# Value products in four steps of a head group, and packed weights split one expert behind their load

## The chip, the cores and the metric

The kernel runs on one NeuronCore of a Trainium2 chip. The metric is the device time of one execution in microseconds: the median of three runs of the kernel before is 1239.41 us (1238.57 to 1241.34).

## The reference

Two fused transformer-like layers over 4096 tokens of width 256 (8 batches of 512). The change lies in layer 0:

```
xn = layernorm(x)
x  = x + attention(xn) + moe(xn)          # layer 0
# attention, 16 heads of 16: softmax(causal(q k^T / 4)) v, then @ Wout + bout
# moe: softmax router over 8 experts, top 2 of (score + gate_b);
#   expert(t) = silu((t w1 + b1) * (t w3 + b3)) w2 + b2, inner width 352
#   sum of the two chosen experts by their scores, plus one shared expert
xn = layernorm(x)
x  = x + gated_scan(xn) + moe2(xn)        # layer 1
```

All values are float32. The kernel keeps that precision by writing a matrix as a 16-bit high part and a 16-bit low part and making each product from three matmuls: high by high, high by low, low by high (`three_products`, L181 to L183).

## The kernel before

**Attention** (`mix_phase`). Each engine has a written-out program, and all of them walk the same steps. A batch has 16 heads, a head 3 steps, so a batch has 48 steps (`at`) and a head group of 4 heads has 12 (`i`, 0 to 11); there are 32 groups. In each step TensorE (PE) issues, in this order: transposed scores of the next head for the exponentials (`scores_k`, L1070 or L1073 and L1074), one unit of untransposed scores of a later group with its causal mask (`scores_q`, L1055, L1058), which VectorE (DVE) reduces to row maxima (L826), and then whatever a table of step numbers puts there. `scores_q` has two banks, so a unit waits until the maxima two units earlier are done. By step number in the batch, and so differently in the four groups of one batch, come transposes of x (steps 1 and 3), the q, k and v products of the next batch (7 and 27, 9 and 30, 33 and 37), transposes and products of the attention's output (14 and 17, 21 and 25) and router logits (39).

`values` (L1091) multiplies exponentials by v for the group before. It takes the causal triangle in key blocks k = 0 to 3 of 512, 384, 256 and 128 columns. Its operands are float32, which runs in two passes, and four heads stand side by side in column tiles of 128x32; all other products of the stage use the whole 128x128 array. The table `AT_VALUES` says which key blocks are issued in which step of a group. Behind k = 2, the last of them, PE signals `pv_done`; ScalarE (ACT) waits for it ahead of the exponentials of a new group's first head (L592) and ahead of the copy of the product in step 11 (L607). The last group's values come after the loop, all in one place.

**Experts** (`experts_phase`). Tiles of 256 tokens: 11 of the shared expert (the head tiles 0 to 10), then 8 routed experts in a runtime loop (37 routed tiles here), then 5 more shared tiles (the tail). A tile's result y has one buffer: DVE's `total_y` (L1707) waits until the y of the tile before is stored. The sync engine (SP) issues nearly all loads and stores on one queue, in the order of its program: in head tile i the load of a part of the packed weights, the tokens of tile i + 3, then at tile 1 the biases and weights of expert 1 and at tile 5 the weights of expert 2, and last the store of tile i - 1 and the rows x1 of tile i + 1. At a change of expert e (`new_expert`) SP loads the biases of e + 1 and the weights of e + 2, and the store of the first tile's y follows.

**Packed weights.** Layer 1's weights lie in one array of 128 rows, cut into 12 parts of 684 columns (342 KB each). A part is loaded in every head tile (two in the last); ACT writes the high halves (`pack_hi`, L1623) and DVE the low halves (`pack_lo`, L1754) of one part in each head tile from 1 to 10, and of two in the first two tail tiles. Nothing reads them before layer 1.

Of the kernel before, what the change touches and what calls it, by code (L numbers as in the profile page):

```python
# [95 lines left out]
AT_MAX = {0: (0, 1), 1: (2, 3)}  # L96
AT_SHARED = (3, 5, 8, 10)
AT_LAST_T, AT_NUMBERS, AT_SLOTS = 40, 14, (26, 28, 30, 32)
AT_VALUES, AT_COPY, AT_TURN, AT_DIVIDE = {5: (0, 3), 8: (1, 2)}, 11, 1, 2


class Carried:
# [1202 lines left out]
def experts_phase(nc, w, dram, consts, route, packed, front, carried):  # L1305
# [6 lines left out]
    with ExitStack() as ctx:  # L1312
# [105 lines left out]
        def _(sp):  # L1418
            def row(t, e):
                return t[e] if isinstance(e, int) else t[bass.ds(e, 1)].rearrange("a m n -> (a m) n")  # L1420

            def load_weights(e, u):

                sp.dma_start(w13_32[:, u, :, :], row(w["w13"], e).rearrange("(c p) n -> p c n", p=P)).then_inc(e_loaded.sem, 16)
                sp.dma_start(w2_32[:, u, 0:2, :], row(w["w2"], e)[0:2 * P, :].rearrange("(m p) n -> p m n", p=P)).then_inc(e_loaded.sem, 16)
                sp.dma_start(w2_32[0:HT[2][1], u, 2, :], row(w["w2"], e)[2 * P:H0, :]).then_inc(e_loaded.sem, 16)

            def load_biases(e, u):

                sp.dma_start(b13[:, u, :], row(w["b13"], e)).then_inc(b_loaded.sem, 16)  # L1430
                for half in range(HALF):
                    if is_int(e, 0):
                        of = dram["x1"][(HEAD_TILES - 1) * ETOK + half * P:(HEAD_TILES - 1) * ETOK + (half + 1) * P, :]
                    else:
                        of = row(w["b2"], e)[0].partition_broadcast(P)
                    sp.dma_start(b2[:, u, half, :], of).then_inc(b_loaded.sem, 16)
# [6 lines left out]
            def new_expert(e, u):  # L1443

                if is_int(e, 0):
                    return
                if is_int(e, E + 1):
                    return
                load_biases(e + 1, 1 - u)
                sp.wait_ge(e_loaded.sem, e_loaded.at(e))  # L1450
                sp.nop(nofuse=True)
                sp.wait_ge(e_hi.sem, e_hi.at(e - 1))
                sp.wait_ge(e_lo.sem, e_lo.at(e - 1))
                sp.nop(nofuse=True)
                load_weights(e + 2, u)
# [13 lines left out]
            def load_pack(n):  # L1469
                if not is_int(n, 0):  # L1470
                    sp.wait_ge(pack_loaded.sem, pack_loaded.at(n - 1))
                cols = bass.ds(n * PACK_PART, PACK_PART)
                sp.dma_start(pack32[:, cols], w["pack"][:, cols]).then_inc(pack_loaded.sem, 16)

            def tile(i, u, before, stage, to_split=None):
                if stage == ROUTED:
                    store(i, dram["y_routed"], i - HEAD_TILES)
                    return
                if stage not in (HEAD, TURN):
                    if stage == 1:  # L1480
                        load_turned(HEAD_TILES + 3, HEAD_TILES + 4, i)
                    store(i, dram["y"], HEAD_TILES + stage)
                    if stage + 2 < TAIL_TILES:
                        load_x1(stage + 2, HEAD_TILES + stage + 2)
                    return
                load_pack(i)
                load_turned(i + 3, i + 3 + (i + 3) // HEAD_TILES, i)
                if is_int(i, 1):
                    sp.wait_ge(b_loaded.sem, b_loaded.at(0))
                    load_biases(1, 1)  # L1490
                    load_weights(1, 1)
                if is_int(i, 5):
                    sp.wait_ge(e_loaded.sem, e_loaded.at(0))
                    load_weights(2, 0)
                if before is not None:
                    store(i - 1, dram["y"], i - 1)
                    if i + 1 < HEAD_TILES - 1:
                        load_x1(i + 1, i + 1)
                if is_int(i, HEAD_TILES - 1):
                    load_pack(PACK_PARTS - 1)  # L1500

            def last(e, u, first):
                if is_int(e, 0):
# [79 lines left out]
        def _(act):  # L1583
# [41 lines left out]
            def tile(i, u, before, stage, to_split=None):  # L1625
                bias = carried.bias[:, :] if stage in (HEAD, TURN) else b13[:, u, :]
                if not is_int(i, 0):
                    bias1(i, bias, 0)
                bias1(i, bias, 1)
                if to_split is not None:  # L1630
                    split_in(to_split, 1 - u, 0, i)
                if next_routed(i, stage):
                    x_part(i + 1)
                bias1(i, bias, 2)
                if stage == TAIL_TILES - 1:
                    first_normalise()
                for m in range(HM):
                    hidden(i, m)
                if stage in (HEAD, TURN) and not is_int(i, 0):
                    pack_part(i - 1)  # L1640
                elif stage in range(2):
                    pack_part(HEAD_TILES - 1 + stage)

            def first_normalise():
                act.wait_ge(front.rstd_s.sem, front.rstd_s.at(0))
# [12 lines left out]

            def after_first(e, u, first):
                split_in(e + 1, 1 - u, 1, first)  # L1660

            def last(e, u, first):
                split_out(e + 1, 1 - u, first)
# [4 lines left out]
        def _(dve):  # L1668
# [54 lines left out]
            def tile(i, u, before, stage, to_split=None):  # L1723
                bias = carried.bias[:, :] if stage in (HEAD, TURN) else b13[:, u, :]
                if not is_int(i, 0):
                    gated(i, bias, 0)
                gated(i, bias, 1)
                if to_split is not None:
                    split_in(to_split, 1 - u, 0, i)
                if next_routed(i, stage):  # L1730
                    x_part(i + 1)
                gated(i, bias, 2)
                for m in range(HM):
                    hidden_lo(i, m)
                if before is not None:
                    total_before(i, before, stage)
                if stage == HEAD and i < PLACED_BY_DVE // PLACED_A_TILE:
                    place(i)
                if stage in (HEAD, TURN) and not is_int(i, 0):
                    pack_part(i - 1)  # L1740
                elif stage in range(2):
                    pack_part(HEAD_TILES - 1 + stage)
                elif stage == TAIL_TILES - 3:
                    first_sums(0)
                    first_sums(1)
                elif stage == TAIL_TILES - 2:
                    first_sums(2)
                    first_sums(3)
                    first_statistics()
# [46 lines left out]

            def after_first(e, u, first):
                split_in(e + 1, 1 - u, 1, first)

            def last(e, u, first):  # L1800
                split_out(e + 1, 1 - u, first)
# [100 lines left out]
for _name, _shape in (("wz", (DC, D)), ("wh", (DC, D)), ("fc1", (DC, LAT)), ("gate", (DC, E)), ("up", (DC, UP)),  # L1902
                      ("w1", (E, INTER)), ("w2", (E, LAT)), ("wg", (DC, D)), ("down", (UP // P, D)), ("fc2", (1, D))):
    PACK[_name] = (_at, _shape)
    _at += _shape[0] * _shape[1]
PACK_PARTS = HEAD_TILES + 1
PACK_PART = -(-_at // PACK_PARTS)
PACKED = PACK_PARTS * PACK_PART

# [727 lines left out]
```

## Time and profile before

| | |
|---|---|
| median of three runs | 1239.41 us (1238.57 to 1241.34) |
| profiled execution | 1239.6 us |
| its span | 1237.8 us |
| PE busy | 1126.3 us, 91% of the span |
| DVE busy | 894.8 us, 72% |
| ACT busy | 674.8 us, 55% |
| POOL busy | 528.3 us, 43% |
| attention, the full pipeline | 63 to 447 us |
| shared head tiles, from tile 0 on | 455 to 516 us |
| routed experts | 536 to 786 us |
| tail tiles | 786 to 821 us |
| layer 1 | 821 to 1238 us |

The span runs from the first to the last instruction that the profile shows; the 1.8 us around it belong to the run's time. Times in rows count from the span's start. A matmul's duration is drawn longer than the distance at which the next one follows it, so gaps of PE are read from start to start.

### The profile page before, as it was taken

The numbers are of one execution on the slowest core, as the hardware profiler recorded it, in microseconds if no ns is written. First come the engines' busy times: TensorE is split into PE (matmuls) and PEld (weight loads), VectorE is DVE, ScalarE is ACT, GpSimd is POOL, SyncE is SP. The second block draws the span as 40 slices with busy tenths as digits, with TensorE's granted clock in tenths as the row PEclk, the third lists the DMA queues.
The fourth block names the chain that finished last, engine by engine and source line by source line (L and its number), as shares of the span: only waits on it lengthen the run. The fifth ranks groups of instructions, "written<-read, shape, count | busy, mean of one in ns | idle before, by whom it ended". The sixth has DMA issues, their size and how long they took to land. (4 is left out here: it accounts for less than half of the span.)

```text
span 1237.8 us, 26768 instructions
## 1 busy us (share of the span) xinstructions
PE 1126.3 (91%) x8899; PEld 748.4 (60%) x8931; DVE 894.8 (72%) x2220; ACT 674.8 (55%) x1464; POOL 528.3 (43%) x743
## 2 busy tenths in 40 slices
PE   6799999999999888989999999979898898988998
PEld 3345555555555467879998888745364554635555
DVE  5878788887887857866666667658667585765866
ACT  2356556565565565566666666536445363553653
POOL 6443333433332349253443444225272543636324
PEclk9799999999999999999999999979998998999999
DMA  6457435534445127652424544422223131341212
GB/s 168 103 87 213 95 86 106 103 76 97 88 90 98 46 80 216 205 180 90 123 81 120 158 125 126 140 86 87 88 75 113 34 102 41 104 128 34 85 34 70
DMA packets 105044, 129.36 MB, mean 105 GB/s; under 512 B 14976, under 2 KB 92736, under 8 KB 103936
## 3 DMA queue, kind: packets, MB, share of 16 engines
q1 hardware_dynamic: 93712, 109.08, 33.3%
q0 software_dynamic: 6912, 18.88, 5.3%
q10 hardware_dynamic: 4336, 0.34, 0.3%
q8 instruction: 46, 0.75, 0.3%
q14 instruction: 38, 0.31, 0.1%
HBM read 84.70 MB, written 43.38 MB: 103 GB/s over the span
## 5 line engine op out<-in xcount | busy, mean ns | idle before, releaser
L594 ACT ACTIVATE p<-bank 128x384 f32<-128x384 f32 (+1 forms) x384 | 191.7, 531 | 185.9 <-PE bank L1070 135.8
L826 DVE TENSOR_REDUCE neg_max<-bank 128x1 f16<-128x384 f32 (+3 forms) x352 | 219.5, 640 | 65.3 <-PE bank L1058 57.3
L511 POOL TENSOR_SCALAR_AFFINE_SELECT p<-p 128x256 f32<-128x256 f32 x256 | 104.9, 414 | 233.8 <-ACT p L594 233.1
L1055 PE MATMUL bank<-k_stack,q_stack 96*128 96x384 f16 (+3 forms) x512 | 132.6, 311 | 22.1 <-DVE neg_max L826 13.4
L2121 POOL TENSOR_TENSOR up_lo<-up_sq,up_hi 128x512 f16<-128x512 f32 x32 | 43.9, 1399 | 159.7 <-ACT up_hi L2178 159.7
L181 PE MATMUL bank<-xT,pack_hi 128*128 128x512 f16 x208 | 85.1, 409 | 28.2 <-ACT l_sc L2182 24.4
L1531 POOL DMA_INDIRECT fetched<-xn_dram,token_now x80 | 80.6, 1008 | 42.9 <-POOL token_now L1527 30.7
L2132 POOL TENSOR_TENSOR he_lo<-he_sq,he_hi 128x512 f16<-128x512 f32 x64 | 79.9, 1269 | 36.6 <-ACT he_hi L2221 36.6
L1070 PE MATMUL bank<-q_stack,k_stack 97*128 97x512 f16 (+1 forms) x256 | 91.1, 359 | 4.2 <-ACT p L594 2.7
L1608 ACT ACTIVATE wqkv<-bank,b 128x256 f32<-128x256 f32 (+1 forms) x126 | 58.5, 469 | 52.3 <-PE bank L183 45.1
L1697 DVE TENSOR_TENSOR h_lo<-h,h_hi 128x256 f16<-128x256 f32 x159 | 68.0, 430 | 25.0 <-ACT h_hi L1617 19.5
L182 PE MATMUL bank<-xT,pack_hi 128*128 128x512 f16 x208 | 84.5, 406 | 0.0
L183 PE MATMUL bank<-xT,pack_lo 128*128 128x512 f16 x208 | 84.4, 406 | 0.0
L1091 PE MATMUL bank<-p,v_aug 128*32 128x512 f32 (+3 forms) x1024 | 83.7, 446 | 0.5 <-POOL p L511 0.5
L1055 PEld LDWEIGHTS bank<-k_stack,q_stack 96*128 96x128 f16 x512 | 44.9, 98 | 59.9 <-DVE neg_max L826 42.4
L1615 ACT ACTIVATE h<-wqkv 128x256 f32<-128x256 f32 x159 | 64.9, 408 | 28.0 <-DVE wqkv L1691 21.7
L1691 DVE SCALAR_TENSOR_TENSOR wqkv<-bank,b,wqkv 128x256 f32<-128x256 f32 (+1 forms) x126 | 58.6, 478 | 25.0 <-ACT wqkv L1608 21.9
L1058 PE MATMUL bank<-mask_qk,identb 128*128 128x128 bf16 (+1 forms) x321 | 76.6, 239 | 0.0
L182 PE MATMUL bank<-pack_lo,up_hi 128*128 128x256 f16 x256 | 69.8, 273 | 0.0
L181 PE MATMUL bank<-pack_hi,up_hi 128*128 128x256 f16 x256 | 69.8, 273 | 0.0
L183 PE MATMUL bank<-pack_hi,up_lo 128*128 128x256 f16 x256 | 69.8, 273 | 0.0
L2106 POOL DMA_INDIRECT rows_k<-y_routed_dram,slot x56 | 56.5, 1009 | 27.7 <-issue 15.9
(348 smaller groups left out, 3376.7 us busy)
## 6 DMA issues: line engine op xcount, KB each, us to landing
w_bc<-wT_dram SPq DMA_DIRECT2D x8, 2048.0 KB, 8.4
y_routed_dram<-y SPq DMA_DIRECT2D x37, 256.0 KB
w<-in_w SPq DMA_DIRECT2D x10, 704.0 KB
pack<-in_pack SPq DMA_DIRECT2D x12, 342.0 KB
xr<-in_x SPq DMA_DIRECT2D x8, 512.0 KB, 6.7
xn_dram<-xn SPq DMA_DIRECT2D x8, 512.0 KB, 3.0
qk_hi_dram<-qk_hi SPq DMA_DIRECT2D x16, 256.0 KB, 2.7
qk_lo_dram<-qk_lo SPq DMA_DIRECT2D x16, 256.0 KB, 3.0
```

The source lines that it names most:

```text
L181: pe.matmul(out, hi_a(c), hi_b(c), start=first and x == 0, stop=False)
L182: pe.matmul(out, hi_a(c), lo_b(c), start=False, stop=False)
L183: mm = pe.matmul(out, lo_a(c), hi_b(c), start=False, stop=last and x == n - 1)
L511: pool.affine_select(out=diagonal, in_=diagonal, pattern=[[0, 2], [1, P]], compare_op=ALU.is_ge, fill=0.0, base=0, channel_multiplier=-1). ...
L594: act.activation(p32[:, s // GH % 2, s % GH, cols], s_bank[n][:, 0:cols.stop - cols.start], ACT.Exp).then_inc(p_exp.sem, 1)
L826: dve.tensor_reduce(neg_max[:, g % 2, 0:GH * TT].rearrange("p (h t) -> p h t", t=TT)[:, heads[0]:heads[-1] + 1, j], a_bank[c % 2][:, 0:len ...
L1055: pe.matmul(to[:, at * w:(at + 1) * w], q_stack[0:STK, u, h0 + h, j * P:(j + 1) * P], k_stack[0:STK, u, h0 + h, 0:w], start=at == 0, stop= ...
L1058: pe.matmul(diagonal, identb[:, :], mask_qk[:, 0:len(heads), :], start=False, stop=True).then_inc(a_psum.sem, 1)
L1070: mm = pe.matmul(to[:, 0:S - n * P], k_stack[0:AUG, u, h, n * P:(n + 1) * P], q_stack[0:AUG, u, h, n * P:S], start=True, stop=True)
L1091: mm = pe.matmul(out_of(g)[VW * h:VW * (h + 1), k * P:S], v_aug[:, b % 2, k, GH * (g % NG) + h, :], p32[:, g % 2, h, P_OFF[k]:P_OFF[k] + S ...
L1531: pool.indirect_dma_start(fetched[:, u, half, :], None, dram["xn"], bass.IndirectOffsetOnAxis(token_now[:, u, half:half + 1], 0)).then_inc ...
L2132: pool.tensor_tensor(he_lo[:, e, :], he_sq[:, e % EB, :], he_hi[:, e, :], ALU.subtract).then_inc(he_lo_s.sem, 1)
```

## The change

Two things. In attention, the value products of a group, issued as key blocks 0 and 3 in step 5 and 1 and 2 in step 8, are issued as one key block in each of the steps 5, 6, 8 and 9. In the experts, the packed weights are cut into 9 parts of 912 columns (467 KB each). None is loaded or split in a head tile, but for the load of part 0 at tile 7. Part e is loaded at the change to expert e, ahead of biases and weights. It is split one expert later, behind the first tile of expert e + 1, the last part in the first tail tile; ACT's and DVE's programs are changed alike, and the diff shows ACT's. In the head tiles SP now issues a tile's store and x1 rows first, and the first weights are spread: biases and the gate and up weights of expert 1 at tile 2, its down weights at tile 3, those of expert 2 at tiles 5 and 6.

```diff
-AT_VALUES, AT_COPY, AT_TURN, AT_DIVIDE = {5: (0, 3), 8: (1, 2)}, 11, 1, 2
+AT_VALUES, AT_COPY, AT_TURN, AT_DIVIDE = {5: (0,), 6: (3,), 8: (1,), 9: (2,)}, 11, 1, 2
...
             def load_weights(e, u):
+                load_gate_up(e, u)
+                load_down(e, u)
...
             def new_expert(e, u):
...
+                load_pack(e)
                 load_biases(e + 1, 1 - u)
...
             def tile(i, u, before, stage, to_split=None):
...
-                load_pack(i)
                 load_turned(i + 3, i + 3 + (i + 3) // HEAD_TILES, i)
-                if is_int(i, 1):
-                    sp.wait_ge(b_loaded.sem, b_loaded.at(0))
-                    load_biases(1, 1)
-                    load_weights(1, 1)
-                if is_int(i, 5):
-                    sp.wait_ge(e_loaded.sem, e_loaded.at(0))
-                    load_weights(2, 0)
                 if before is not None:
                     store(i - 1, dram["y"], i - 1)
                     if i + 1 < HEAD_TILES - 1:
                         load_x1(i + 1, i + 1)
-                if is_int(i, HEAD_TILES - 1):
-                    load_pack(PACK_PARTS - 1)
+                if is_int(i, 2):
+                    sp.wait_ge(b_loaded.sem, b_loaded.at(0))
+                    load_biases(1, 1)
+                    load_gate_up(1, 1)
+                if is_int(i, 3):
+                    load_down(1, 1)
+                if is_int(i, 5):
+                    sp.wait_ge(e_loaded.sem, e_loaded.at(0))
+                    load_gate_up(2, 0)
+                if is_int(i, 6):
+                    load_down(2, 0)
+                if is_int(i, 7):
+                    load_pack(0)
...
-                if stage in (HEAD, TURN) and not is_int(i, 0):
-                    pack_part(i - 1)
-                elif stage in range(2):
-                    pack_part(HEAD_TILES - 1 + stage)
+                if is_int(stage, 0):
+                    pack_part(E)
...
             def after_first(e, u, first):
                 split_in(e + 1, 1 - u, 1, first)
+                if not is_int(e, 0):
+                    pack_part(e - 1)
...
-PACK_PARTS = HEAD_TILES + 1
+PACK_PARTS = E + 1
```

On PE, steps 5 and 6 in the third group of a batch: the key block of 128 columns stood with that of 512; now it stands behind the three score products of step 6 (+ rows stand now, - rows before).

```order
 L1058 MATMUL bank<-mask_qk,identb 128x128
 L1091 MATMUL bank<-p,v_aug 32x512 x4
+L1070 MATMUL bank<-q_stack,k_stack 128x512
+L1055 MATMUL bank<-k_stack,q_stack 128x384
+L1058 MATMUL bank<-mask_qk,identb 128x128
 L1091 MATMUL bank<-p,v_aug 32x128 x4
-L1070 MATMUL bank<-q_stack,k_stack 128x512
-L1055 MATMUL bank<-k_stack,q_stack 128x384
-L1058 MATMUL bank<-mask_qk,identb 128x128
 L181 MATMUL bank<-xT,wqkv 128x512
```

The last row is the first of that step's k products; in the other groups the scores of step 7 follow. Steps 8 and 9 are changed in the same way, with the key blocks of 384 and 256 columns:

```order
 L1058 MATMUL bank<-mask_qk,identb 128x128
 L1091 MATMUL bank<-p,v_aug 32x384 x4
+L1070 MATMUL bank<-q_stack,k_stack 128x512
+L1055 MATMUL bank<-k_stack,q_stack 128x512
+L1058 MATMUL bank<-mask_qk,identb 128x128
 L1091 MATMUL bank<-p,v_aug 32x256 x4
-L1070 MATMUL bank<-q_stack,k_stack 128x512
-L1055 MATMUL bank<-k_stack,q_stack 128x512
-L1058 MATMUL bank<-mask_qk,identb 128x128
```

The key block of 256 columns, the last of a group, is issued one step of scores later. On SP, head tiles 0 and 1 before (`w_32` are an expert's weights, `b` its biases, `turned` a tile's tokens, `xr` rows of x1):

```order
L1473 DMA pack<-in_pack 128x684
L1463 DMA turned<-xnT_dram 128x1024
L1473 DMA pack<-in_pack 128x684
L1463 DMA turned<-xnT_dram 128x1024
L1430 DMA b<-in_b 128x6
L1436 DMA b<-in_b 128x256 x2
L1424 DMA w_32<-in_w 128x2x704
L1425 DMA w_32<-in_w 128x2x256
L1426 DMA w_32<-in_w 96x256
L1467 DMA y_dram<-y 128x2x256
L1441 DMA xr<-x_dram 128x2x256
```

and head tiles 0 to 3 now:

```order
L1472 DMA turned<-xnT_dram 128x1024 x2
L1476 DMA y_dram<-y 128x2x256
L1449 DMA xr<-x_dram 128x2x256
L1472 DMA turned<-xnT_dram 128x1024
L1476 DMA y_dram<-y 128x2x256
L1449 DMA xr<-x_dram 128x2x256
L1438 DMA b<-in_b 128x6
L1444 DMA b<-in_b 128x256 x2
L1429 DMA w_32<-in_w 128x2x704
L1472 DMA turned<-xnT_dram 128x1024
L1476 DMA y_dram<-y 128x2x256
```

The store of tile 0 stood behind three bias and three weight loads; now it follows the tokens alone, and it is the store of tile 2 that stands behind biases and the larger weights. At a change of expert SP's program now begins with the pack load:

```order
+L1480 ISA
+L1482 ISA
+L1482 DMA pack<-in_pack 128x912
+L1438 ISA
+L1438 DMA b<-in_b 128x6
+L1444 ISA
+L1444 DMA b<-in_b 128x256 x2
+L1459 ISA
+L1461 REGISTER_ALU
+L1429 ISA
```

The first two of these and the load are new; the biases, the weights and the first y store behind them are what stood there before.

## Rows read from the trace of the kernel before

**Rows 1.** Windows: length, busy us (instructions) of PE, PEld, DVE, ACT, POOL; PEclk, DMA, GB/s.
```profile
63.00:447.00 384.00, 360.17 (x3151) 201.52 (x3178) 312.67 (x823) 224.54 (x473) 136.65 (x280) 0.99 0.46 96
455.00:516.00 61.00, 54.74 (x513) 48.47 (x514) 50.38 (x144) 33.84 (x89) 42.10 (x67) 0.97 0.74 221
```

**Rows 2.** TensorE's timeline, first group of a batch: start, duration, instruction, [idle, releaser].
```profile
205.27 0.22 PE L1058 MATMUL bank<-mask_qk,identb 128*128 128x128 bf16 x1
205.64 0.39 PE L181 MATMUL bank<-xT,wqkv 128*128 128x512 f16 x1
...
207.33 0.22 PE L1058 MATMUL bank<-mask_qk,identb 128*128 128x128 bf16 x1
207.48 1.28 PE L1091 MATMUL bank<-p,v_aug 128*32 128x384 f32 x16
208.70 0.39 PE L1070 MATMUL bank<-q_stack,k_stack 97*128 97x512 f16 x1
```

**Rows 3.** VectorE's timeline, same place.
```profile
204.90 0.68 DVE L712 TENSOR_TENSOR xT<-bank,xT 128x512 f16<-128x512 f32 x1
```

**Rows 4.** TensorE's timeline, second group, step 9.
```profile
221.53 0.22 PE L1058 MATMUL bank<-mask_qk,identb 128*128 128x128 bf16 x1
221.90 0.28 PE L181 MATMUL bank<-wout_hi,oT_hi 128*128 128x256 f16 x1 [0.15 <-DVE oT_lo L813]
```

**Rows 5.** TensorE's timeline, fourth group and the first of the next batch.
```profile
246.08 0.27 PE L1074 MATMUL bank<-q_stack,k_stack 97*128 97x256 f16 x1
246.40 0.39 PE L1055 MATMUL bank<-k_stack,q_stack 96*128 96x512 f16 x1
...
253.88 0.34 PE L1055 MATMUL bank<-k_stack,q_stack 96*128 96x384 f16 x1 [0.24 <-DVE neg_max L826]
```

**Rows 6.** TensorE's timeline, third group, step 9.
```profile
236.04 0.22 PE L1058 MATMUL bank<-mask_qk,identb 128*128 128x128 bf16 x1
236.10 0.27 PE L181 MATMUL bank<-wqkv,xT 128*128 128x256 f16 x1
```

**Rows 7.** SP's DMA issues, head tile 1.
```profile
462.96 0.33 SPq L1473 DMA_DIRECT2D pack<-in_pack  x1
...
467.76 1.02 SPq L1467 DMA_DIRECT2D y_dram<-y  x1
```

**Rows 8.** VectorE's timeline, head tile 2.
```profile
475.70 0.76 DVE L1707 TENSOR_TENSOR y<-bank,xr 128x256 f32<-128x256 f32 x2 [5.07 <-DMA y_dram<-y]
...
478.22 0.86 DVE L1754 TENSOR_TENSOR pack_lo<-pack,pack_hi 128x684 f16<-128x684 f32 x1
```

**Rows 9.** TensorE's timeline, head tile 2.
```profile
476.51 0.39 PE L181 MATMUL bank<-shared_out,h_hi 128*128 128x256 f16 x1 [4.08 <-DVE y L1707]
```

**Rows 10.** Busy time by engine, four microseconds of head tile 2, columns as in rows 1.
```profile
476.00:480.00 4.00, 3.49 (x20) 2.62 (x21) 4.00 (x14) 0.49 (x2) 4.00 (x6) 0.60 0.71 176
```

**Rows 11.** TensorE's waits, head tiles: total us, times, longest us.
```profile
PE bank L181 <- DVE wqkv L1691: 0.9, 3, 0.4
PE bank L1886 <- DVE wqkv L1691: 0.8, 1, 0.8
```

**Rows 12.** TensorE's timeline, first routed tile.
```profile
536.49 0.28 PE L181 MATMUL bank<-gT_hi,w_hi 128*128 128x256 f16 x1 [1.68 <-DVE gT_lo L1684]
```

**Rows 13.** SP's DMA issues, a change of expert.
```profile
662.05 0.38 SPq L1425 DMA_DIRECT2D w<-in_w  x1
662.61 0.97 SPq L1426 DMA_DIRECT2D w<-in_w  x1
663.85 1.03 SPq L1467 DMA_DIRECT2D y_routed_dram<-y  x1
```

**Rows 14.** TensorE's waits, routed experts.
```profile
PE bank L181 <- DVE y L1707: 3.3, 2, 2.6
PE bank L181 <- DVE gT_lo L1684: 2.7, 3, 1.5
```

**Rows 15.** Busy time by engine, five microseconds behind a change of expert, columns as in rows 1.
```profile
664.00:669.00 5.00, 4.47 (x42) 3.84 (x40) 2.51 (x6) 3.73 (x11) 2.47 (x4) 1.00 1.00 313
```

More of the change, by code:

```diff
@@ L1422, in load_weights, with load_gate_up, load_down @@
             def load_weights(e, u):
+                load_gate_up(e, u)
+                load_down(e, u)
+            def load_gate_up(e, u):
                 sp.dma_start(w13_32[:, u, :, :], row(w["w13"], e).rearrange("(c p) n -> p c n", p=P)).then_inc(e_loaded.sem, 16)
+            def load_down(e, u):
                 sp.dma_start(w2_32[:, u, 0:2, :], row(w["w2"], e)[0:2 * P, :].rearrange("(m p) n -> p m n", p=P)).then_inc(e_loaded.sem, 16)
@@ L1738, in tile @@
                     place(i)
[L1739 to L1743, printed above, removed]
+                if is_int(stage, 0):
+                    pack_part(E)
+                if stage == TAIL_TILES - 3:
                     first_sums(0)
@@ L1798, in after_first @@
                 split_in(e + 1, 1 - u, 1, first)
+                if not is_int(e, 0):
+                    pack_part(e - 1)
             def last(e, u, first):
```

## The prediction

> **What bounds the kernel now.** I read the busy time by stage first, then TensorE's (PE's) timeline in each stage that the change touches, for what its idle time waits for. PE is busy for 360.17 of the 384.00 us of attention and for 54.74 of the 61.00 us of the shared head tiles [rows 1]: it is the bound in both, so an edit counts by what it does to PE's gaps. In attention the gaps are short. Into a value block PE loses time of itself: the mask product L1058 before it is followed after 0.06 us when a 16-bit product comes next (236.04 to 236.10), and after 0.15 us when the value block comes next (207.33 to 207.48) [rows 2, 6]. Other gaps are waits for a VectorE (DVE) result. In the head tiles one gap is large: PE sits idle for 4.08 us at 476.51, since DVE's y had waited 5.07 us for the store of the tile before [rows 8, 9].
>
> **Value products in four pieces.** No product is added. What is added is two more changes into the column-tiled form and two more out of it, per head group, in 31 groups (the last group after the loop is not changed). One change in costs 0.15 - 0.06 = 0.09 us. For the change out, the block takes 1.22 us from its first start to the next L1070 [rows 2]. Its 640 columns of float32, at four cycles of the granted full clock of 2.4 GHz, are 1.07 us (an estimate from that clock, granted to 0.99 here [rows 1]). That leaves 0.15. Together 0.24 us a block, so at most 2 x 0.24 x 31 = 14.9 us.
>
> The Trainium skill ("TensorEngine Tiling (Array Packing)", section "Key Properties") says that changing the tiling mode drains the engine, which speaks against this change; the 0.09 us before a block in this trace agrees with it. By that rule alone every piece would be paid, and the term is the 14.9 us.
>
> But a piece placed in a step where PE waits anyway costs nothing. I went through one batch, four groups, by their waits. The first group: the piece of step 6 falls before step 7's wait for the low half of x, 205.27 to 205.64, 0.31 us beyond the mask's 0.06 (DVE's L712 ends at 205.58) [rows 2, 3]; absorbed. The piece of step 9 is paid: +0.24. The second group: the wait behind step 9 for oT_lo is 0.31 us long too, 221.53 to 221.90 [rows 4]; absorbed, and the piece moved into step 6 has step 8's wait behind it. The third group shows no wait (L181 follows the mask in 0.06 us [rows 6]), both pieces paid: +0.48. The fourth: at step 8 PE waits 0.21 us, 246.08 to 246.40 less the 0.11 of 256 columns, for the maxima of an earlier unit [rows 5]; the step-6 piece falls into it. The products' end, pv_done, comes a step later here, and the exponentials of a head on ScalarE (ACT) with it; the first wait behind it on PE is one of 0.24 us on DVE [rows 5], which I take to absorb the last piece. The waits of step 8 in the second and the fourth group may shrink a little further since scores come earlier between the pieces: -0.1 each. Sum 0.24 + 0 + 0.48 + 0 - 0.2 = +0.52 a batch, times 31/4 = 7.75: **+4.0 us**. The ends are -1.6 (nothing paid, 0.21 gained once a batch) and +14.9.
>
> **The head tiles.** Before, SP issues pack, three bias and three weight loads, then the store of y: the store is issued at 467.76, 4.8 us after the tile's first load at 462.96 [rows 7]. Its data then queue behind 1 MB of weights, and DVE's next y waits 5.07 us [rows 8]. After, the store is ahead of them. PE's wait of 4.08 us goes, and another 0.16 that the row hides, since a row of 0.27 us is drawn past the 0.11 us at which the next could follow: -4.24. After the idle time PE's granted clock is 0.60 over 476 to 480 [rows 10]; twelve products run at 0.21 instead of 0.11, about -1.35. The part of 684 columns that DVE splits in each head tile (0.86 us [rows 8]) goes. With it DVE's work in a head tile was 6.3 us (its y, sums, splits and pack part between two y's, 475.70 to about 482.0) against 54 products x 0.109 = 5.9 on PE. Without it 5.4: PE no longer waits for DVE's gated sums, 0.9 us in three waits and 0.8 before the placing products [rows 11], with 0.16 hidden in each: -2.3. At the first routed tile PE waits 1.68 us for gT_lo [rows 12], and the split of tile 10 stands ahead of that on DVE: -0.8. Sum **-8.7**, ends -6 and -10.
>
> What comes late next is the store of tile 2, now behind the biases and the 704 KB of the first weights. DVE's y needs it two tiles of 5.9 us after the store before it, so 11.8 us. Before, from the first load at 462.96 to the landing that frees DVE at 475.70 were 12.7 us [rows 7, 8]; now 342 KB of pack and 352 KB of weights less stand ahead, 2.2 us at the 313 GB/s of a busy stretch [rows 15], so I put the landing at 10.5 us. The spare is about 1.3 us; cost 0, end +1.1.
>
> **The routed experts.** Every change of expert now begins with a pack load of 467 KB, ahead of biases, weights and the first y store in SP's queue. Two SP issues of this kind stand 0.56 us apart (662.05, 662.61), and the store at 663.85 follows the last of them without a wait for y [rows 13]: SP itself is late there, so the 0.56 goes through to it. At 313 GB/s [rows 15] the load takes 1.5 us of transfer. The load is issued before the biases, into a stretch in which the DMA engines still have room, so I take 0.65 in all, near the issue alone; ends 0.05 (SP catches up) and 0.56 + 1.5 = 2.1. PE waits behind these stores at five of the eight changes, twice for DVE's y and three times for gT_lo behind it, 3.3 + 2.7 us [rows 14]. There a delay passes on in full; at the other three I take half: 6.5 x 0.65 = **+4.2**, ends +0.3 and +14. The splitting itself (0.86 x 912/684 = 1.15 us on DVE [rows 8]) lies in DVE's idle time ahead of gT_lo and costs nothing; if that cover is gone, at most 1.15 x 8 = 9.
>
> **The sum.** 4.0 - 8.7 + 4.2 = -0.5 us. The profiled execution took 1239.6 (its span of 1237.8 and 1.8 around it): 1239.1 by it. It stands 0.2 above the median of the three runs, so the prediction is **1238.9 us**.
>
> **The rivals.**
> Every change of tiling is paid (slower): attention +14.9 instead of +4.0, time 1250. For it: every existing block pays on both sides. Against it: the waits of 0.2 to 0.3 us next to three of four groups. It decides from +7.0 us in attention, 0.9 a batch. Chance 0.15.
> The pack load hides and the head gain is whole (faster): routed +0.3, time 1235; with the scores coming earlier in attention as well (-1.6), 1229.4. For it: three of the eight changes leave PE without a wait. Against it: SP comes to the y store late already, and a further issue lies on its path. Chance 0.33.
> The pack load delays the y store by its whole transfer (slower): 6.5 x 1.8 = 11.7 instead of 4.2, time 1246.4. For it: one queue, and the store behind everything. Chance 0.09.
> The y store's wait is moved, not removed: tile 2 or 3 then waits as tile 1 did, 4.24 + 1.35 = 5.6, time 1244.5. For it: 960 KB still stand ahead of one store. Against it: the estimated spare of 1.8. Chance 0.07.
>
> **How the numbers follow.** 0.2%, 2.5 us, is about what a measurement of this kernel can tell from no change. My forecast's case, the three terms nearly cancelling within that, has 0.36. Faster has the 0.33; slower the 0.15 + 0.09 + 0.07 = 0.31. The likeliest's own range is 1236.4 to 1241.4. For 8 in 10 it reaches down to the fast rival with part of attention's gain, 1231.5, and up to a slow rival of middle size, 1247.5, leaving a tenth on each side.
>
> **What would show it.** Head stretch: DVE's y without a DMA wait, PE near 5.9 us a tile, the stretch near 53 us; a DMA wait of over a microsecond at tile 3's y would be the moved stall. Routed stretch: PE's waits behind the y stores near 10 us instead of 6.0, the stretch 4 us longer. Attention: four value blocks a group, PE's stretch about 4 us longer. Longer by over 7, or shorter at all, and my account of who absorbs a piece is wrong.

## The result: slower by one per cent, and where the trace has it

The changed kernel takes 1252.3 us (median of ten runs, 1249.7 to 1256.1). Against the kernel before, run beside it (1240.4), the ratio is 1.010 with an interval of 1.008 to 1.012: about 12 us slower, above the end of the range at 1247.5. One of the ten runs of the kernel before took 2022.9 us, and the ratio leaves it out.

The profiled execution took 1248.0 us, with a span of 1246.5 us. It is shorter than the other runs, so some 4 us of the median are in no row below. Two more cautions. The start, up to the first value product, is 1.6 us shorter here than before, and it varies from profile to profile without a change. Layer 1, whose code no kernel here touches, lies between 406.1 and 412.0 us in the profiles. Totals are therefore taken from the timed comparisons, and stages from the profiles.

The first and last starts of the products that bound the stages, from the views by line and by tile of the changed kernel (operation, count, shortest, median and longest duration in ns, first to last start in us, forms):

```profile
L1091 PE MATMUL bank<-p,v_aug x1024: 271/444/617, 61.5 to 450.6; 128*32 128x512 f32 x43, 128*32 128x384 f32 x43, 128*32 128x256 f32 x43, 128*32 128x128 f32 x42
L181 PE MATMUL bank<-turned,shared_in x132: 269/273/283, 451.4 to 521.7; 128*128 128x256 f16 x88, 128*96 128x256 f16 x44
L1898 PE MATMUL bank<-in_column,in_lane x64: 211/213/215, 507.8 to 511.0; 128*128 128x114 f16 x64
L183 PE MATMUL bank<-gT_hi,w_lo x228: 271/273/418, 524.5 to 783.2; 128*128 128x256 f16 x76, 128*96 128x256 f16 x38
L181 PE MATMUL bank<-turned,w_hi x48: 269/273/421, 787.3 to 814.9; 128*128 128x256 f16 x32, 128*96 128x256 f16 x16
L181 PE MATMUL bank<-pack_hi,xT x64: 166/166/169, 830.2 to 1197.9; 128*128 128x8 f16 x64
```

With the same rows of the kernel before, the stages are (us):

| stage | before | changed | difference | forecast |
|---|---|---|---|---|
| attention, first to last value product | 383.5 | 389.1 | +5.6 | +4.0 |
| head tiles, first token product to the placing products | 64.4 | 56.4 | -8.1 | -8.7 |
| routed experts, first (524.3 in the changed kernel) to last product of `gT` | 251.1 | 258.9 | +7.9 | +4.2 |
| from there to the first product of the tail | 2.5 | 4.1 | +1.5 | in the row above |
| tail, up to the first product of layer 1 | 39.7 | 42.9 | +3.2 | 0 |

The head tiles are shorter as forecast. In three windows of ten microseconds, PE now has no gap and the full clock, where [rows 9, 10] had a wait of 4.08 us and a granted clock of 0.60. One short wait for a store is left, 0.98 us on VectorE (DVE) instead of the 5.07 of [rows 8], and PE does not notice it (windows of busy time with the columns of [rows 1], then DVE's timeline, changed kernel):

```profile
466.00:476.00 10.00, 10.00 (x94) 9.21 (x93) 9.73 (x29) 5.96 (x17) 10.00 (x18) 1.00 0.37 111
476.00:486.00 10.00, 10.00 (x94) 9.09 (x92) 9.12 (x26) 6.29 (x17) 10.00 (x18) 1.00 0.76 244
486.00:496.00 10.00, 10.00 (x93) 9.06 (x92) 9.38 (x28) 4.53 (x13) 10.00 (x19) 1.00 0.55 171
...
486.49 0.76 DVE L1719 TENSOR_TENSOR y<-bank,xr 128x256 f32<-128x256 f32 x2 [0.98 <-DMA y_dram<-y]
```

The routed experts lost twice what was forecast, 9.4 us with the row below them. PE's waits behind the y stores, changed kernel (total us, times, longest us), answer to [rows 14]: 12.5 us in the first two rows instead of 6.0.

```profile
PE bank L181 <- DVE y L1719: 8.7, 5, 4.6
PE bank L181 <- DVE gT_lo L1696: 3.8, 3, 1.5
PE bank L181 <- DVE wqkv L1703: 1.8, 1, 1.8
```

The longest of these waits is at the first change of expert, and it costs more than its length. Behind it PE's granted clock is 0.50, the lower of its two levels (1.2 and 2.4 GHz), for five microseconds: 24 products stand 0.21 us apart instead of 0.11, some 2.4 us more. Behind the shorter wait of the kernel before, the clock stays full (wait, then window with the columns of [rows 1]; kernel before, then changed kernel):

```profile
556.25 0.28 PE L181 MATMUL bank<-w_hi,h_hi 128*128 128x256 f16 x1 [2.55 <-DVE y L1707]
557.00:562.00 5.00, 5.00 (x48) 4.60 (x47) 3.65 (x9) 2.98 (x8) 0.40 (x1) 1.00 0.40 122
...
552.82 0.39 PE L181 MATMUL bank<-w_hi,h_hi 128*128 128x256 f16 x1 [4.56 <-DVE y L1719]
553.00:558.00 5.00, 5.00 (x25) 3.47 (x24) 2.75 (x8) 2.17 (x6) 0.00 (x0) 0.50 0.15 52
```

The routed row also holds a gain: the wait for `gT_lo` of [rows 12] fell from 1.68 to 0.26 us. The forecast had counted that with the head tiles, at 0.8.

```profile
531.05 0.28 PE L181 MATMUL bank<-gT_hi,w_hi 128*128 128x256 f16 x1 [0.26 <-DVE gT_lo L1696]
```

The third row of the waits, 0.3 us in the kernel before, is a wait at the end of the last expert. SP's issues there, and the wait on ScalarE (ACT) that starts it (timelines, changed kernel; the last row is ACT's wait in the kernel before):

```profile
777.52 0.38 SPq L1482 DMA_DIRECT2D pack<-in_pack  x1
778.09 0.37 SPq L1438 DMA_DIRECT2D b<-in_b  x1
...
781.06 2.50 SPq L1434 DMA_DIRECT2D w<-in_w  x1
783.82 0.40 SPq L1476 DMA_DIRECT2D y_routed_dram<-y  x1
...
786.13 1.19 ACT L1620 ACTIVATE wqkv<-bank,b 128x256 f32<-128x256 f32 x3 [4.90 <-DMA b<-in_b]
...
780.76 1.19 ACT L1608 ACTIVATE wqkv<-bank,b 128x256 f32<-128x256 f32 x3 [3.36 <-DMA b<-in_b]
```

The last expert has two tiles only, so the tail's biases, loaded at its change, are needed soon. ACT waited 3.36 us for them before and waits 4.90 now that a pack load stands ahead of them. Also, the last weight issue takes 2.50 us on SP, and the y store comes behind it.

### The profile page after: what moved, and what is told of

The parts are those of the page before. It is cut to its first block and busy times, and to the rows that moved or that the text cites. A ratio compares the mean times of both kernels' runs of the same rounds, so it can differ in the third digit from the quotient of the medians.

```text
span 1246.5 us, 26807 instructions
## 1 busy us (share of the span) xinstructions
PE 1137.7 (91%) x8899; PEld 743.6 (60%) x8931; DVE 897.9 (72%) x2217; ACT 677.1 (54%) x1461; POOL 528.2 (42%) x743
## 5 line engine op out<-in xcount | busy, mean ns | idle before, releaser
L1543 POOL DMA_INDIRECT fetched<-xn_dram,token_now x80 | 80.4, 1005 | 42.9 <-POOL token_now L1539 30.7
L1091 PE MATMUL bank<-p,v_aug 128*32 128x512 f32 (+3 forms) x1024 | 94.6, 444 | 0.1
L2118 POOL DMA_INDIRECT rows_k<-y_routed_dram,slot x56 | 56.4, 1008 | 27.3 <-issue 15.9
```

The lines of the kernel that those rows point to most:

```text
L1091: mm = pe.matmul(out_of(g)[VW * h:VW * (h + 1), k * P:S], v_aug[:, b % 2, k, GH * (g % NG) + h, :], p32[:, g % 2, h, P_OFF[k]:P_OFF[k] + S ...
L1543: pool.indirect_dma_start(fetched[:, u, half, :], None, dram["xn"], bass.IndirectOffsetOnAxis(token_now[:, u, half:half + 1], 0)).then_inc ...
```

## The experiments

Theory after the two traces, "terms add": the value pieces cost about 6 us, the head tiles give 8 back, and the pack loads at the changes of expert together with something in the tail take 12. Rivals: the pieces carry it all; the splitting in the experts, not the load, is what costs; the load's bytes cost, not its place in SP's queue. Each kernel was timed beside the kernel before; a ratio's interval is given with it, and differences in us are ratios times the time of before.

**The pieces alone.** The kernel before with one line changed:

```diff
-AT_VALUES, ... = {5: (0, 3), 8: (1, 2)}, ...
+AT_VALUES, ... = {5: (0,), 6: (3,), 8: (1,), 9: (2,)}, ...
```

> Only the value products are moved (four pieces at four steps); experts and packed weights as before. In the trace of the changed kernel the stretch from the first to the last value product is 389.1 us instead of 383.5. Theory 'terms add': +5.7 us by this alone, about 1246, the extra time in the third and fourth group of each batch (+0.5 us each), nearly none in the first two. Rival 'the measured +12 us is the pieces': they are paid at every change of tiling, +12 to +15 us, in all four groups. Second rival 'noise of the two profiles': below +2 us.

Measured 1.0052 (1.0025 to 1.0079): +6.4 us, and an attention stretch of 390.8 us. It is the sum theory's number; the rival of +12 is outside the interval. By group (mean of six batches in this trace), the extra time is 0.09, 0.18, 0.49 and 0.49 us.

**The packed weights and the head order alone.** The changed kernel with the old table of value steps.

> Only the packed weights and the order of loads in the head tiles are changed; value products as before. Theory 'terms add': head tiles -8.1, routed experts up to the tail +9.4, tail +3.2 as in the trace of the changed kernel, in sum about +4.5 us, 1245. Rival 'the pieces carry it all': this alone is what was forecast, -4.5 us, 1236.

Measured 1.0028 (1.0009 to 1.0048): +3.5 us, not the forecast -4.5. Head stretch 56.4, routed stretch 261.9, tail 42.6. With the pieces' +6.4 that is 9.9 us, against about 12 for both together; the intervals overlap. So the pieces are about one half of the loss, and the rival that gives them all of it falls. The other half is what is left where the loads and the tail cost more than the head tiles gave back.

**The loads moved away, the splitting left where it is.**

```diff
             def new_expert(e, u):
-                load_pack(e)
...
-                if is_int(i, 7):
-                    load_pack(0)
+                if i < PACK_PARTS:
+                    load_pack(i)
```

> As pack_only, but all nine pack loads are issued in the head tiles 0 to 8, last in each tile, and none at a change of expert; the splitting stays one per expert. Theory 'the load in the queue delays biases, weights and the y store': the routed stretch falls back to that of before (about 251 us from its first to its last product on the routed tokens, PE's waits near 6 us), head gain kept: about -8 us, 1232. Rival 'the splitting on ScalarE and VectorE, not the load, is what lengthens the experts': as pack_only, about +4.5.

Measured 0.9957 (0.9937 to 0.9977): -5.3 us, so 8.8 us less than with the loads at the changes of expert. The routed stretch is 248.4 us. The splitting of a part per expert costs nothing that can be seen; the rival falls.

**The loads left at the change of expert, behind the first store.** SP issues the load once the expert's first y store is issued:

```diff
-            over_experts(sp, prologue, new_expert, tile, lambda e, u, first: None, last, ...)
+            over_experts(sp, prologue, new_expert, tile,
+                         lambda e, u, first: None if is_int(e, 0) else load_pack(e), last, ...)
```

> As pack_only, but at a change of expert the pack load is issued behind the store of the expert's first tile instead of ahead of the biases. Theory 'place in the queue': biases, weights and that store are where they were, so most of the +9.4 us goes, about -4 us or better, 1236. Rival 'the 467 KB themselves fill the DMA engines, wherever they stand': the following stores are late instead, between 1240 and 1245.

Measured 0.9956 (0.9936 to 0.9976): -5.4 us, routed stretch 251.1. The same bytes in the same stretch cost nothing that the time shows when they stand behind the store. By the profiles the routed stretch is 2.7 us longer than with the loads in the head tiles, and the head stretch, 56.5 against 57.7, 1.2 us shorter.

**A load of 8 KB in the same place.** As the kernel with the loads in the head tiles, and at each change of expert:

```diff
             def new_expert(e, u):
+                load_extra(e)
                 load_biases(e + 1, 1 - u)
...
+            def load_extra(n):
+                sp.dma_start(extra[:, :], w["pack"][:, bass.ds(n * PACK_PART, 16)]).then_inc(extra_loaded.sem, 16)
```

> As pack_loads_in_head (all pack loads in the head tiles, splitting one part per expert), with one additional load of 8 KB into a buffer that nothing reads, where the pack load of 467 KB stood at each change of expert. It keeps the issue and takes away the transfer. pack_only measured 8.8 us more than pack_loads_in_head (ratios 1.0028 and 0.9957). Theory 'the issue': one more issue of 0.56 us in SP's queue makes nearly all of it, at least +3.5 us over pack_loads_in_head, 1233 or more. Rival 'the transfer': 467 KB on the DMA engines ahead of biases, weights and store make it, below +1.5 us over pack_loads_in_head.

Measured 1.0012 (0.9990 to 1.0033): +1.5 us, so about 6.8 us over the kernel without this load, and a routed stretch of 255.5 against 248.4. Either ratio is sure to some 2.5 us only. One issue more in SP's queue, with next to no bytes, makes a large part of the cost: three quarters by the times (6.8 of 8.8 us), one half by the routed stretches (7.1 of 13.5). About half of the 7.1 falls at the first change of expert, where PE waits 3.93 us instead of 2.15 and 16 products behind the wait run at half clock. SP's timeline shows it; the same change of expert with the small load, then without it:

```profile
651.90 0.38 SPq L1483 DMA_DIRECT2D extra<-in_pack  x1
652.49 0.35 SPq L1440 DMA_DIRECT2D b<-in_b  x1
...
656.39 0.64 SPq L1436 DMA_DIRECT2D w<-in_w  x1
657.30 0.41 SPq L1478 DMA_DIRECT2D y_routed_dram<-y  x1
```

```profile
648.84 0.38 SPq L1438 DMA_DIRECT2D b<-in_b  x1
...
652.89 0.50 SPq L1434 DMA_DIRECT2D w<-in_w  x1
653.66 0.62 SPq L1475 DMA_DIRECT2D y_routed_dram<-y  x1
```

From the first issue to the store there are 5.40 us with it and 4.82 without: 0.58. But the y that this store takes was ready at 655.20 and 652.22, so the store is 2.10 us late with the load and 1.44 without. Summed over the eight changes (store's issue less the end of DVE's y), the stores are 15.0 us late with the small load, 8.7 without, 9.2 in the kernel before and 18.8 with the whole load. DVE's waits for these stores follow: 22.0, 17.0, 18.1 and 26.0 us.

**The load behind the weights, still ahead of the store.**

```diff
             def new_expert(e, u):
-                load_pack(e)
                 load_biases(e + 1, 1 - u)
...
                 load_weights(e + 2, u)
+                load_pack(e)
```

> As pack_only, but at a change of expert the pack load is issued behind biases and weights and still ahead of the store of the first y. Theory 'the store is what waits': SP's store is issued as late as in pack_only, 18.8 us late over the eight changes against 9.2 in the kernel before, and PE waits as long: between +2 and +4.5 us over before. Rival 'the biases and weights are what come late': with them in their old place the cost goes, about -4 us, as pack_behind_store.

Measured 1.0071 (1.0045 to 1.0098): +8.8 us, worse than with the load ahead of the biases, and above what was expected. The rival falls clearly: biases and weights in their old place do not help. The stores' issue is 15.4 us late in sum, less than the 18.8 with the load ahead of the biases, but DVE waits longer for them, with 467 KB now directly ahead of the store's data (DVE's waits, this kernel):

```profile
DVE y L1719 <- DMA y_routed_dram<-y: 29.6, 8, 6.8
```

So both seem to count, the issue ahead of the store and the bytes ahead of it; it is the store that waits.

**The order of the head tiles alone.** Twelve parts loaded and split in head and tail tiles as before; SP's program of the head tiles as in the changed kernel, the pack load last in each tile:

```diff
-                load_pack(i)
                 load_turned(i + 3, ...)
-                (biases, weights at tiles 1 and 5)
                 if before is not None:
                     store(i - 1, ...)
...
+                (biases, weights at tiles 2, 3, 5 and 6)
+                load_pack(i)
```

> Only SP's order in the head tiles is changed (stores and x1 rows first, first weights spread over tiles 2, 3, 5 and 6, the pack load last in each tile); twelve parts are still loaded and split in head and tail tiles, value products as before. The head stretch (first token product to the placing products) was 64.4 us before and 56.4 in the changed kernel. Theory 'order and split are two terms': the wait for the store and the half clock behind it go, 5.6 us, and the 2.3 us of waits for VectorE stay: stretch about 58.8, time about -5.5 us. Rival 'order alone': stretch about 56.4, -8 us. Rival 'it is the pack traffic': the store of each tile now stands behind the pack load of the tile before, waits come back, no gain.

Measured 0.9984 (0.9961 to 1.0007), no change that can be told, and a head stretch of 63.2 us: nearer to the rival of a stall that comes back than to either gain. The wait is now elsewhere (timelines of this kernel: ACT, DVE, PE):

```profile
481.89 0.77 ACT L1635 ACTIVATE pack_hi<-pack 128x684 f16<-128x684 f32 x1 [5.76 <-DMA pack<-in_pack]
...
482.69 0.87 DVE L1766 TENSOR_TENSOR pack_lo<-pack,pack_hi 128x684 f16<-128x684 f32 x1 [3.20 <-ACT pack_hi L1635]
...
484.11 0.27 PE L181 MATMUL bank<-turned,shared_in 128*128 128x256 f16 x1 [3.75 <-DVE wqkv L1703]
```

The pack part, behind biases and weights in the queue, is late; ACT and DVE, whose programs put the tile's gated sums behind its split, wait for it, and PE waits for those. So the order alone does not bring the head's gain; with the splits moved out as well it is there. What the splits moved out alone, in the old order, would bring was not tried.

**One half of the pieces.** Key block 3 alone moved to step 6 (`{5: (0,), 6: (3,), 8: (1, 2)}`), and key block 2 alone moved to step 9 (`{5: (0, 3), 8: (1,), 9: (2,)}`).

> Only key block 3 is moved from step 5 to step 6; blocks 1 and 2 stay together in step 8. Theory 'a piece next to a wait is free': paid in the third group of a batch alone (+0.24), free in the first (wait for x's low half), in the second and the fourth (wait of step 8): about +0.25 us a batch, +2 us in all. Rival 'every piece costs': half of the +6.4 us that both together measured, +3.2, or up to +7.4 if each is paid in full.

> Only key block 2 is moved from step 8 to step 9, and with it the end of the products that ScalarE waits for; blocks 0 and 3 stay together in step 5. Theory 'a piece next to a wait is free': paid in the first group (+0.24), the third (+0.24), the fourth (+0.24, since the late end comes back as a wait of the next group's first scores for the exponentials), free at its place in the second, where a later wait for the row maxima adds +0.2: about +0.6 to +0.9 us a batch, +5 to +7 us. Rival 'every piece costs alike': +3.2 us.

Measured 1.0019 (0.9995 to 1.0043) for step 6, +2.3 us, and 1.0060 (1.0036 to 1.0084) for step 9, +7.4 us. The first cannot be told from nothing; the second is 4.5 to 10.4 us, and holds the +6.4 of both moves together. The profiles put it lower: attention stretches of 381.0 and 387.1 us, so -2.5 and +3.6, against +7.3 with both moves. By group, in the traces step 6 changes the four groups by -0.10, -0.23, +0.25 and +0.03 us: paid in the third alone, as expected, and made good in the first two. Step 9 changes them by -0.13, +0.24, +0.24 and +0.47: paid in the third and the fourth, and in the second, where a later wait was expected. In the first group the piece was expected at +0.24 and does not show.

**All four blocks in one place.** The reverse, `{8: (0, 3, 1, 2)}`, one block instead of two.

> The reverse of the change to the value products: all four key blocks of a group in one place, step 8, everything else as before. Theory 'a change of tiling costs 0.24 us unless a wait lies next to it': one block of 1.22 us less per group but longer waits of VectorE behind a block of 2.3 us: a gain of at most 0.24 x 31 = 7.4 us, and since PE then waits for row maxima, between -5 and +3 us. Rival 'a long block starves VectorE and ScalarE': PE's waits for row maxima grow by more than the 7.4 us saved, +3 us or more.

Measured 1.0139 (1.0109 to 1.0169): +17 us, as the rival had it (+3 or more). One change of tiling less per group is worth nothing where the block holds back DVE's next scores for 2.3 us. PE's waits for row maxima over the attention stretch are 17.9 us (7.4 before), and for ACT's exponentials 6.1 (4.4) (this kernel):

```profile
PE bank L1055 <- DVE neg_max L826: 17.9, 51, 1.0
PE bank L1073 <- ACT p L594: 6.1, 9, 1.5
```

**The tail.** All kernels with nine parts have a tail of 42.1 to 44.3 us, and the one split in its first tile. Two kernels on top of the one with the load behind the store: the last part split in the second tail tile; and ten parts, with a split in both tiles.

```diff
-                if is_int(stage, 0):
+                if is_int(stage, 1):
                     pack_part(E)
```

> As pack_behind_store, with the last part split in the second tail tile instead of the first. All kernels with one split in the tail, in its first tile, have a tail of 42.1 to 43.2 us (first shared product of the tail to the first product of layer 1), those with a split in each of the first two tiles 39.7 to 40.2. Theory 'the place of the last split': about 40 us, 3 us less than pack_behind_store. Rival 'something else in the tail, such as when PE's own stalls fall': 42 to 43 us again, no change.

> As pack_behind_store, with ten parts (two loaded in the head tiles, one behind the first store of each expert) and a split in each of the first two tail tiles, as the kernel before has it. Theory 'the tail is shorter when its second tile splits a part too': tail about 40 us, the time 3 us below pack_behind_store. Rival: 42 to 43 us, no change.

Measured 0.9920 (0.9898 to 0.9943), -9.9 us, with a tail of 39.5 us, and 0.9947 (0.9921 to 0.9973), -6.6 us, with a tail of 39.1. The intervals of the times overlap that of the kernel with the load behind the store (-5.4), but by the profiles the tail's 3 us hang on whether its second tile splits a part. Why is not settled. In the changed kernel PE stalls in the tail's early products with no releaser that the profile can name ("issue"), and later waits for DVE, which at that point sums the routed rows; with the split in the second tile the unnamed stalls are shorter and the wait for DVE is gone (PE, changed kernel, then the last kernel but one):

```profile
802.15 0.27 PE L182 MATMUL bank<-turned,w_hi 128*128 128x256 f16 x1 [0.85 <-issue]
804.27 0.37 PE L182 MATMUL bank<-turned,w_hi 128*128 128x256 f16 x1 [1.13 <-issue]
811.31 0.28 PE L181 MATMUL bank<-turned,w_hi 128*128 128x256 f16 x1 [0.98 <-DVE wqkv L1703]
```

```profile
791.31 0.27 PE L181 MATMUL bank<-w_hi,h_hi 128*128 128x256 f16 x1 [0.49 <-issue]
792.02 0.27 PE L182 MATMUL bank<-w_lo,h_hi 128*128 128x256 f16 x1 [0.44 <-issue]
792.73 0.28 PE L183 MATMUL bank<-w_hi,h_lo 128*128 128x256 f16 x1 [0.44 <-issue]
```

The unnamed stalls are not the whole of it. Start to start, they take 3.3 us in the kernel before, with its tail of 39.7, and 3.6 in the changed one. Between the two kernels that differ in the place of the split alone (tails of 43.2 and 39.5), PE's waits for DVE make 2.6 of the 3.7 us and the unnamed stalls 0.9. The changed kernel also ran 25 products of the tail at half clock instead of 16. What the unnamed stalls are, and why a split of DVE and ACT moves the waits, no run here tells; in every trace most of them lie within 3 us of the end of GpSimd's (POOL's) eight gathers of the routed rows.

The kernel with the split in the second tail tile is faster than both: 1229.0 us against 1239.4 for the kernel before, run beside it. It keeps the old value steps, the new head order and one split per expert, and it issues the pack load behind the first store.

## Why the prediction was wrong, step by step

**Head tiles, right in the time, one step not.** Of the -8.7, -7.9 belong to this row, where the trace has -8.1; the seven other kernels with this part show 56.3 to 57.7 us instead of 64.4. The other -0.8 came as -1.4 in the routed row. The spare of 1.3 us ahead of tile 2's store (1.8 where the rival names it) was not there. Counted from the first bias issue at 475.58, its landing took 10.9 us, near the 10.5 of the forecast, but DVE was ready for it after 9.9, not 11.8, and waited 0.98 us. That PE lost nothing by it, as forecast, was not the spare's doing. The rival of the moved stall did not happen here, but the order alone shows that it lay close by: there the stall moved to the split.

**Routed experts, the step that failed.** The term was +4.2; the loads at the changes of expert measured 8.8 us (the kernel with the packed weights and the head order alone, less the one with the loads moved away). The mechanism was named rightly: SP comes late to the store, and an issue ahead of it passes through to DVE and PE. The delay per change was the size that was off. It was taken as 0.65 us, little more than the 0.56 of the issue in [rows 13]. Measured over the eight changes it is (18.8 - 8.7) / 8 = 1.3 us at the store's issue, of which the small load alone makes (15.0 - 8.7) / 8 = 0.8. The rest comes with the load's bytes, which were taken to lie in idle time; SP's own issue of the weights behind them took 2.50 us at the last change. That 6.5 of 8 changes pass the delay on was not clearly off: 8.8 us for 1.26 us a change are 7.0. But one price was put at nothing. A longer wait also cost clock, 2.4 us of the changed kernel behind its first change; the head tiles' term had counted such a price, 1.35 us, and this term had not. The rival with the whole transfer in the delay, +11.7, was nearer to the 8.8.

**Tail and last change, not forecast.** The part gave the tail's split no cost and did not ask what the biases, queued behind the new load, are needed for. They cost 1.5 us at the end of the last expert, where ACT already waited 3.36 us for them, and the tail took another 3.2.

**Attention, too small, and three groups of four wrong.** A piece costs what was worked out: in the changed kernel the block of 256 columns stands 0.15 us behind the mask, and takes 0.57 us from there. The 384 columns more of the block in [rows 2] take 0.65 us more, so 256 columns are 0.43, and 0.09 + 0.14 = 0.23 remain. That follows the rule of the Trainium skill ("TensorEngine Tiling (Array Packing)", section "Key Properties") that a change of tiling mode drains the engine. But it does not by itself give the time: of 14.9 us by the rule, 6.4 were measured, and one block fewer made the kernel slower. The third group's +0.49 was forecast as +0.48. The others came as +0.09, +0.18 and +0.49, for forecasts of +0.24, -0.1 and -0.1 (kernel with the pieces alone): that the first group's miss offsets part of the others is luck. The fourth group shows the miss, and what of its step held (PE's timeline, then a row of ACT's, changed kernel):

```profile
248.99 0.27 PE L1074 MATMUL bank<-q_stack,k_stack 97*128 97x256 f16 x1
249.10 0.38 PE L1055 MATMUL bank<-k_stack,q_stack 96*128 96x512 f16 x1
...
250.70 0.22 PE L1058 MATMUL bank<-mask_qk,identb 128*128 128x128 bf16 x1
250.85 0.64 PE L1091 MATMUL bank<-p,v_aug 128*32 128x256 f32 x8
251.42 0.34 PE L1070 MATMUL bank<-q_stack,k_stack 97*128 97x384 f16 x1
...
251.93 0.27 PE L1074 MATMUL bank<-q_stack,k_stack 97*128 97x256 f16 x1
252.26 0.39 PE L1070 MATMUL bank<-q_stack,k_stack 97*128 97x512 f16 x1
...
251.61 1.36 ACT L594 ACTIVATE p<-bank 128x512 f32<-128x512 f32 x3 [1.83 <-PE bank L1091]
```

The wait of step 8 is gone (0.11 us between the first two rows, against 0.32 in [rows 5]), as forecast. The last piece was to be absorbed by a wait for DVE a group later. That wait is only replaced: the next scores for the exponentials start at 252.26, 0.22 us later than the 0.11 behind the row before. They need a bank that the first of ACT's three exponentials at 251.61 frees, and these waited 1.83 us for the end of the value products. ACT did not wait for value products in the kernel before; in the changed one it does 23 times between 100 and 400 us, once a group (view of line L1091, who waited for it: us, times):

```profile
  ACT p L594: 35.3, 23
```

So ACT's wait rests on a trace. That the piece of step 9 makes the fourth group's +0.5 is shown by the kernel with step 9 alone (+0.47 there, +0.03 with step 6 alone). That about half of it comes through ACT's wait is read from the rows of one batch; ACT waits in the other groups too, and what that costs PE there is not shown.

**The sum.** +4.0 - 8.7 + 4.2 was -0.5. As measured by themselves, the terms are +6.4 for the pieces, about -8 for the head tiles, +8.8 for the loads and +3 for the tail, about +10, with 12 (10 to 15) for the whole. The loads' term was too small by half, the pieces' by a third, and the tail's was missing; all three misses point the same way, and two of them came from an edit costed by the idle time that it would fill.

## What to carry to other kernels

In a queue of DMA issues with a latency-critical store, price a new load by what stands behind it, not by the bytes or the idle time of the DMA engines alone. The same 467 KB in eight places cost 9 us ahead of the store and nothing that could be told behind it, and 8 KB ahead of it some 7. A longer wait of PE is not priced by its length alone: look at the granted clock behind it. Work that is moved out of the way of an engine should be looked at from its last user: a signal that comes one step later (the end of the value products, the biases) is a wait for whoever was already waiting for it. And splitting a block that starves another engine has an optimum: here two blocks are better than one and than four, by 17 and 6 us.

## What the runs showed that was not expected

A single issue of 8 KB made the store 0.8 us later at each change of expert, though two issues stand 0.56 to 0.59 us apart; the difference is not explained. By the times, the second half of the pieces cost about as much as both halves and the first half nothing that can be told, though both add one block per group at the same price. PE's clock fell to half behind a wait of 4.56 us at the first change of expert and stayed full behind 2.55 us in the kernel before; in the kernel with the old value steps it also fell behind a wait of 2.32 us at a later change, so the length of the wait alone does not tell. And the tail is 3 us longer or shorter by the tile in which one part of 912 columns is split, through waits for DVE and stalls of PE for which the profile has no releaser.
